# Even attention steps, DMA-filled key tiles and a shift split on GpSimd in a fused attention and expert kernel

### What is the reference?

```python
x = x + attention(layernorm(x), ctx, ctx)   # softmax(q k / sqrt(8)) v
h = layernorm(x)
s = sigmoid(h @ Wr.T + br)                  # 32 experts in 8 groups
gate = top_6(s within the 4 best groups), normalised, times 2.5
moe = sum over e of gate[:, e] * (relu(h @ W1[e].T) ** 2 @ W2[e].T)
x = x + relu(h @ Ws1.T) ** 2 @ Ws2.T + moe
```

### What was edited?

GpSimd now splits the shifts (`shifts`) and adds the attention residual. Padded key tiles are three instead of two. GpSimd multiplies out only those of batches 0 and 1; it clears the third once, and batches 2 to 7 get the four nonzero blocks of each half by DMA out of `k_hi`. The product that yields `k_parts` moves from GpSimd to ScalarE. Values are read from `v_all` with no copy. The attention loops are written out, and TensorE's side pieces (transposes, values) are given their own places among the eight steps. In the tail, the low parts of the shared weights stand behind the residuals.

```diff
-        k_pad = [sb(f"k_pad{n}", [P, KVH, KV4, P], F32R) for n in range(2)]
-        v_cur = [sb(f"v_cur{n}", [P, KV, VW]) for n in range(2)]
+        k_pad = [sb(f"k_pad{n}", [P, KVH, KV4, P], F32R) for n in range(KEY_TILES)]
...
+            def fill_keys(b):
+
+                chunk = [first <= b < end for first, end in KEY_PARTS].index(True)
+                tile = b % KEY_TILES
+                for half in range(KVH):
+                    sp.wait_ge(k_terms_ready, chunk + 1)
+                    if b < KEY_TILES:
+                        sp.wait_ge(k_pad_cleared, 1)
+                    else:
+                        sp.wait_ge(st_done, KV * (b - KEY_TILES) + KV4 * (half + 1))
+                    for k in range(KV4):
+                        rows = slice(k * ROWS, (k + 1) * ROWS)
+                        sp.dma_start(k_pad[tile][rows, half, k, :].bitcast(F32),
+                                     k_hi[rows, b, half * P:(half + 1) * P].bitcast(F32)) \
+                          .then_inc(k_pad_filled[tile][half], 16)
...
-            for j in range(-SHARED, SHARED):
+            for j in range(-SHARED, 0):
+                weights1(0, j)
+                weights2(0, j)
+            for b in range(2, B):
+                fill_keys(b)
+            for j in range(SHARED):
                 weights1(0, j)
                 weights2(0, j)
...
             def scores(b, p, n):
 
                 half, g = divmod(n, GROUP)
+                tile = b % KEY_TILES
+                if g == 0 and b < EARLY:
+                    pe.wait_ge(k_pad_ready, KVH * b + half + 1)
+                elif g == 0:
+                    pe.wait_ge(k_pad_filled[tile][half], 16 * KV4 * ((b - EARLY) // KEY_TILES + 1))
                 if g == 0:
-                    pe.wait_ge(k_pad_ready, KVH * b + half + 1)
                     pe.wait_ge(t1_copied, FILLS * b + half + 1)
                 wait_reuse(pe, s_reduced, KV * b + n - 1)
-                pe.matmul(ps[:, n % 2, :], qT[p][:, half, g, :], k_pad[p][:, half, :, :].rearrange("p k t -> p (k t)"),
+                pe.matmul(ps[:, n % 2, :], qT[p][:, half, g, :], k_pad[tile][:, half, :, :].rearrange("p k t -> p (k t)"),
                           start=True, stop=True).then_inc(s_done, 1)
 
...
                 pe.wait_ge(probs_ready, KV * b + KV4 * (half + 1))
-                cols = v_cur[p][:, :, :].rearrange("p h w -> p (h w)")
                 for k in range(KV4):
...
 
-            def attention(i, step, back=True, late=True, more=True):
-
-
-                b, p = 2 * i + step, step % 2
...
+            def attention(b):
+
+                p = b % 2
                 for n in range(KV):
                     scores(b, p, n)
-                    if back:
+                    if b > 0:
                         shifted_scores(b - 1, 1 - p, n)
-                    if back and n == 1:
+                    if n == (0 if b > 0 else 2):
+                        queries(b, p, 1)
+                    if b > 0 and n == 1:
                         shifted_queries(b - 1, 1 - p, 1)
-                    if late and n == 1:
-                        values(b - 2, p, 1)
-                    if n == 2:
-                        queries(b, p, 1)
-                    if late and n == 3:
+                    if b > 1 and n == 2:
+                        values(b - 2, 1)
+                    if b < B - 1 and n == (7 if b in (1, 2) else 3):
+                        queries(b + 1, 1 - p, 0)
+                    if b > 1 and n == 4:
                         turn_values(b - 2)
-                    if back and n == 5:
-                        values(b - 1, 1 - p, 0)
-                    if n == (KV - 2 if back else KV - 1):
-                        if more:
-                            queries(b + 1, 1 - p, 0)
+                    if n == (5 if b > 0 else 6):
                         shifted_queries(b, p, 0)
+                    if b > 0 and n == 6:
+                        values(b - 1, 0)
 
             pe.wait_ge(consts_loaded, 16)
             pe.wait_ge(cleared, 2)
             queries(0, 0, 0)
-            attention(0, 0, back=False, late=False)
-            attention(0, 1, late=False)
-            attention(1, 0)
-            with pe.Fori(*PAIRS_B) as i:
-                for step in (1, 2):
-                    attention(i, step)
-            attention(FINAL_B, 1, more=False)
+            for b in range(B):
+                attention(b)
 
             def turn_tokens(n):
...
@@ -474,17 +495,18 @@
             for n in range(KV):
                 shifted_scores(last_b, 1, n)
                 if n == 1:
-                    values(last_b - 1, 0, 1)
+                    shifted_queries(last_b, 1, 1)
                 if n == 2:
-                    shifted_queries(last_b, 1, 1)
+                    values(last_b - 1, 1)
                 if n == 3:
+                    pe.wait_ge(s_reduced, KV * B)
+                    turn_tokens(0)
+                if n == 4:
                     turn_values(last_b - 1)
-                if n == 5:
-                    values(last_b, 1, 0)
-            pe.wait_ge(s_reduced, KV * B)
-            turn_tokens(0)
+                if n == 6:
+                    values(last_b, 0)
             turn_tokens(1)
-            values(last_b, 1, 1)
+            values(last_b, 1)
             turn_values(last_b)
             pe.wait_ge(wr_ready, 1)
...
                 eng.wait_ge(q_norm_ready, end)
                 eng.activation(q_hi[:, first - DIRECT:end - DIRECT, :], xn[:, first:end, :], ACT.Copy).then_inc(q_hi_ready, 1)
 
-            def attention(i, step, late=True, more=True, splits=()):
-
-                b, p = 2 * i + step, step % 2
-                weights_of(b - 1, range(0, 2))
+            def attention(b):
+
+                p = b % 2
+                weights_of(b - 1, range(0, 1))
+                copy_queries(b, p, 1)
+                weights_of(b - 1, range(1, 2))
                 copy_shifted(b - 1, 1 - p, 1)
-                if late:
+                weights_of(b - 1, range(2, 3))
+                if b > 1:
                     values_of(b - 2)
-                weights_of(b - 1, range(2, 3))
-                copy_queries(b, p, 1)
-                weights_of(b - 1, range(3, 6))
-                for n in splits[1:]:
-                    q_hi_of(n - 1)
-                weights_of(b - 1, range(6, 7))
-                if more:
+                weights_of(b - 1, range(3, 4))
+                if 2 < b < B - 1:
                     copy_queries(b + 1, 1 - p, 0)
+                weights_of(b - 1, range(4, 5))
+                if b == 2:
+                    q_hi_of(1)
+                weights_of(b - 1, range(5, 6))
                 copy_shifted(b, p, 0)
-                weights_of(b - 1, range(7, KV))
-                for n in splits[-1:]:
-                    q_hi_of(n)
+                weights_of(b - 1, range(6, KV))
+                if b in (1, 2):
+                    copy_queries(b + 1, 1 - p, 0)
+                    q_hi_of(0 if b == 1 else 2)
 
             def w1_hi_of(i, j):
                 eng.wait_ge(w1_loaded[j % 2], 16 * (turn(i, j) + 1))
...
                 first, end = KEY_PARTS[n]
                 eng.wait_ge(k_loaded[0 if first < EARLY else 1], 16)
                 eng.activation(k_hi[:, first:end, :], krep[:, first:end, :], ACT.Copy).then_inc(k_hi_ready, 1)
+                eng.wait_ge(consts_loaded, 16)
+                eng.wait_ge(k_hi_ready, n + 1)
+                eng.activation(k_parts[:, first:end, :], k_hi[:, first:end, :].bitcast(F32), ACT.Copy, scale=coef) \
+                   .then_inc(k_less_ready, 1)
 
...
@@ -659,12 +688,8 @@
                 w2_hi_of(0, j)
             copy_queries(1, 1, 0)
             copy_shifted(0, 0, 0)
-            attention(0, 1, late=False, splits=(0,))
-            attention(1, 0, splits=(1, 2))
-            with eng.Fori(*PAIRS_B) as i:
-                for step in (1, 2):
-                    attention(i, step)
-            attention(FINAL_B, 1, more=False)
+            for b in range(1, B):
+                attention(b)
 
             def xT_hi_of(n):
...
 
             weights_of(B - 1, range(0, 2))
+            copy_shifted(B - 1, 1, 1)
+            weights_of(B - 1, range(2, 3))
             values_of(B - 2)
-            weights_of(B - 1, range(2, 3))
-            copy_shifted(B - 1, 1, 1)
-            weights_of(B - 1, range(3, 6))
-            weights_of(B - 1, range(6, KV))
+            weights_of(B - 1, range(3, 5))
             xT_hi_of(0)
+            weights_of(B - 1, range(5, KV))
             xT_hi_of(1)
             values_of(B - 1)
...
 
                 for n in ns:
+                    if n % KV4 == 0:
+                        wait_reuse(dve, shift_ready, KVH * (b - 1) + n // KV4 + 1)
                     dve.wait_ge(s_done, KV * b + n + 1)
...
                 if 4 + n < B:
                     queries(4 + n)
 
-            def attention(i, step, late=True, between=None):
-
```

(144 more changed lines are left out.)

### What does the profiler show before the change?

The page is one execution under the profiler, slowest core; times in us unless marked ns, Lnnn a source line. Parts: engine busy times, 40 slices in busy tenths (PEclk is TensorE's granted clock), DMA queues, the critical chain, the costliest instruction groups (busy, mean ns, idle before and its releaser), DMA issues.

```text
span 305.0 us, 4462 instructions
## 1 busy us (share of the span) xinstructions
PE 278.6 (91%) x1296; PEld 203.9 (67%) x1296; DVE 191.3 (63%) x338; ACT 189.9 (62%) x299; POOL 111.2 (36%) x154
## 2 busy tenths in 40 slices
PE   0398979999998898999999999999999999999894
PEld 0254545556554676778888888888888888888673
DVE  2999888788894779248355464453554645535554
ACT  2156867677777455577765766657657666576431
POOL 2796554344260318036332333233323332330220
PEclk9999999999999999999999999999999999999998
DMA  6700000000020101266545363363453543563103
GB/s 220 278 0 1 0 3 1 2 0 0 0 69 0 38 0 34 54 226 212 168 152 150 115 186 119 122 180 111 143 167 105 173 135 130 169 234 104 34 3 138
DMA packets 16269, 30.30 MB, mean 99 GB/s; under 512 B 2144, under 2 KB 10976, under 8 KB 16128
## 3 DMA queue, kind: packets, MB, share of 16 engines
q1 hardware_dynamic: 16112, 29.89, 31.2%
q10 hardware_dynamic: 144, 0.26, 0.2%
HBM read 28.96 MB, written 1.18 MB: 99 GB/s over the span
## 4 chain that ended last, share of the span: by engine, by line
PE 72%; DVE 18%; DMA 3%; ACT 3%; issue 3%; POOL 1%; DVEq 0%; SPq 0%; ACTq 0%; POOLq 0%
PE ps L465 27%; PE ps L435 25%; PE ps L344 5%; PE ps L312 5%; DVE shift L815 4%; PE ps L331 3%; PE ps L302 2%; PE ps L322 2%; DMA gate_bc<-gate_scratch 2%; DVE qsplit L822 2%; DVE qsplit L827 1%; DMA x_all<-x_in 1%; DVE act_lo L1040 1%; DVE xn L773 1%; PE ps L353 1%
## 5 line engine op out<-in xcount | busy, mean ns | idle before, releaser
L1040 DVE TENSOR_TENSOR act_lo<-act,act_hi 128x1024 fp32r<-128x1024 f32 x33 | 41.0, 1243 | 70.3 <-ACT act_hi L636 70.2
L465 PE MATMUL ps<-act_hi,w_hi 128*128 128x512 f32 x136 | 53.6, 394 | 1.8 <-DVE act_lo L1040 1.8
L1036 DVE TENSOR_TENSOR act<-probs,gate_bc 128x1024 f32<-128x1024 f32 x30 | 45.2, 1506 | 13.2 <-DMA gate_bc<-gate_scratch 9.9
L465 PE MATMUL ps<-act_lo,w_hi 128*128 128x512 f32 x136 | 53.3, 392 | 0.0
L465 PE MATMUL ps<-act_hi,w_lo 128*128 128x512 f32 x136 | 53.0, 389 | 0.0
L1125 POOL TENSOR_TENSOR w_lo<-w_raw,w_hi 128x256 fp32r<-128x256 f32 x32 | 30.3, 947 | 60.2 <-ACT w_hi L606 60.2
L435 PE MATMUL ps<-xT_hi,w_hi 128*128 128x512 f32 x128 | 50.9, 397 | 0.0
L435 PE MATMUL ps<-xT_lo,w_hi 128*128 128x512 f32 x128 | 50.6, 396 | 0.0
L435 PE MATMUL ps<-xT_hi,w_lo 128*128 128x512 f32 x128 | 50.6, 395 | 0.0
L1130 POOL TENSOR_TENSOR w_lo<-w_raw,w_hi 128x256 fp32r<-128x256 f32 x34 | 27.1, 796 | 61.3 <-ACT w_hi L611 61.3
L815 DVE TENSOR_REDUCE shift<-ps 128x4 f32<-128x512 f32 x64 | 42.9, 680 | 8.6 <-PE ps L312 8.3
(11 more groups left out here) (123 smaller groups left out, 367.2 us busy)
## 6 DMA issues: line engine op xcount, KB each, us to landing
gate_bc<-gate_scratch SPq DMA_DIRECT2D x30, 512.0 KB, 4.1
w_raw<-w_in SPq DMA_DIRECT2D x68, 128.0 KB, 2.1
v_all<-v_in SPq DMA_DIRECT2D x1, 1024.0 KB, 10.1
krep<-gate_scratch SPq DMA_DIRECT2D x2, 512.0 KB, 4.6
out<-x_all SPq DMA_DIRECT2D x4, 256.0 KB, 2.2
x_all<-x_in SPq DMA_DIRECT2D x1, 768.0 KB, 6.4
krep<-krep_in SPq DMA_DIRECT2D x1, 768.0 KB, 7.8
krep<-krep_in ACTq DMA_DIRECT2D x1, 256.0 KB, 4.4
```

The lines of the kernel that those rows point to most:

```text
L465: last = pe.matmul(ps[:, 2 * c + h, :], w[p][:, c, :], a[p][:, toks], start=first and k == 0, stop=final and k == 2)
L1036: dve.tensor_tensor(act[j % 2][:, :], hid[:, slot, :], gates, ALU.mult).then_inc(act_done, 1)
L1040: dve.tensor_tensor(act_lo[j % 2][:, :], act[j % 2][:, :], act_hi[j % 2][:, :].bitcast(F32), ALU.subtract) \
```

### How fast was the old version?

| | |
|---|---|
| time, median of three | 306.56 us |
| profiled execution: its own time, its span | 306.91 us, 305.0 us |
| PE, DVE, ACT, POOL busy over the span | 91%, 63%, 62%, 36% |
| attention: first scores to last shifted score | 13.3 to 95.4 us |
| granted TensorE clock in each 10 us up to 120 us | 1.00 |
| in the chain: one score (L312) or shifted score (L331) | 0.23 us |
| in the chain: four transposes of 128x128 (L302, L322, L353) | 0.44 us |
| in the chain: half of a batch's values (L344) | 0.99 us |
| in the chain: a score after values (64.34 us), after other transposes (66.37 us) | 0.43, 0.49 us |
| second shift split of batches 0, 1, 2 starts (L822, chain) | 20.9, 32.2, 42.3 us |
| maximum of one score tile (L815) | 0.68 us, 0.60 us back to back |
| ScalarE copy or exponential of 128x512 (L553, L558, L566, L572) | 0.60 us, 0.54 us back to back |
| split of the shifts on VectorE (L822 + L827), each 128x16, 28 to 82 us, mean | 0.59 + 0.34 us |
| the shortest split on VectorE (85.28 us) | 0.18 + 0.19 us |
| GpSimd arithmetic on 128x4 or 128x6 (L1109 to L1115) | 0.20 us |
| padded key tile on GpSimd (L1089), half a batch | 1.05 us |
| residual add on VectorE (L848), 128x256 | 0.42 us |
| GpSimd subtraction of 128x256 (L1125) | 0.74 us |
| chain from the last attention transpose to the router gate | 98.2 to 122.4 us |

### Did it help?

About level: a run takes 0.45% more time than it did.

The changed kernel takes 308.28 us, the median of 15 runs (306.3 to 309.12), against 306.56 us before; the ratio is 1.0045, 95% interval 1.0028 to 1.0063. It is slower, by about half a per cent. In the profiled executions the span goes from 305.0 to 305.9 us. Beside that, the time outside the span is 2.5 to 2.95 us in 12 of the 15 runs of the changed kernel, against about 1.8 us in the runs of the kernel before. What that part is made of, no trace shows. Over all runs the mean span is 305.41 us, against 304.99 us for the kernel before in the runs beside the experiments: 0.4 us more. So the larger part of the measured slow-down lies outside the span.

A forecast was written before the change was run, and what follows sets the result against it. TensorE was taken to bound the attention near 8.5 us a batch, the rest being the wait for the shifts. Gains of 3.5 and 3 us, less about 1 us in the tail, made 5.5 us: 301.1 us, between 298.0 and 304.8.

The forecast's parts named there:

- What bounds the attention: Steady attention batches: TensorE alone needs near 8.5 us of 9.39; batches 3 to 7 gain about 0.7 us each, 3.5 us.
- the wait for the shifts on VectorE: Attention: the rest of the 9.39 us batch above TensorE's 8.5; moving the split to GpSimd takes VectorE to about 7.
- the cast of 0.18 us: Attention shifts: VectorE's 16-column cast took 0.52 us while GpSimd multiplied a key tile, 0.18 us with GpSimd idle.
- Early batches: Start of the attention: batches 1 and 2, which took 11.3 and 10.1 us, gain some 3 us together.
- The tail: Behind the attention, up to the router: gives back about 1 us, through the last residual add and waiting weight loads.
- a residual add at 0.74 in place of 0.42 us: Tail, chain to the router: the last residual add costs 0.74 instead of 0.42 us.
- weight loads that wait: Tail: weight loads of expert 0 and 1 wait behind low parts placed after the residuals; ScalarE may stall.
- The experts behind it are TensorE's and do not change: Experts behind the tail: TensorE's work, forecast to stay the same, with no gain or loss.
- the way to slower: Late handovers and a late weight load hold the router up by 3 us, giving 308.5 us; chance of slower 0.07.
- late handovers on GpSimd: Attention, every half batch: GpSimd's handovers arrive late, behind its own copies; part of the case ending at 308.5 us.
- a late weight load: Tail: the late load holds up ScalarE and with it the router by 3 us; part of the 308.5 us case.

### Why was the prediction wrong?

**Main cause.** The attention gained 5.3 us, and the stage behind it gave back 6.2 us. In the profile, the last transposes of the attention moved from 98.24 to 92.92 us, and the start of the DMA that brings the gate's rows back, the last step before the experts need the gate, from 127.48 to 128.38 us. Two things did that together. GpSimd's long operations fell beside VectorE's short ones on the chain to the router's gate and held them up. TensorE ran out of other work meanwhile, and its clock fell to half behind each wait. By the two profiles, the held-up add for the group sums cost 2.1 us, the held-up normalisations 1.5 us, and the low clock 0.9 us behind the first wait and 1.4 us behind the second. With the low parts of the weights back in about their old order on GpSimd, and its 2.40 us subtraction made to wait for the router's sums, the changed kernel took 302.46 us, 4.3 us less than the kernel before, with the new attention untouched.

The forecast was 5.5 us less and the kernel took 1.7 us more, a miss of 7.2 us. By the two profiled executions the tail is 5.2 us of it and the attention 1.2 us. The rest, 0.8 us, is time outside the span, whose cause stays open. Over all runs the mean span grew by 0.4 us, from 304.99 to 305.41 us.

**What bounds the attention: right in kind.** The prediction read that TensorE needs about 8.5 us a batch, and that the wait for the shifts on VectorE made it 9.39. Afterwards a batch took 8.28 us. That is 1.1 us each, where 0.7 us was forecast. One figure was misread: the cast of 0.18 us was taken for one with GpSimd idle, but GpSimd was at work there on 128x4 operations; with GpSimd idle, at 89.79 us, it took 0.16 us.

**Early batches: wrong in size.** The prediction gave batches 1 and 2 together 3 us. From the second shift split of batch 0 to that of batch 2 they took 19.4 us in place of 21.3, so they gained 1.9 us. But batch 0, which the prediction put at nothing, lost 1.1 us: its second split started at 22.04 in place of 20.94 us. The first score of batch 3 also came 0.7 us later than before: TensorE stood still for 0.79 us ahead of it while ScalarE copied its queries, whose transposes now stand straight ahead of it. The product behind the key parts had moved from GpSimd to ScalarE, which now made key parts between 16.6 and 20.7 us, ahead of the copy of the next queries. TensorE waited 1.30 us for that copy and then ran at half speed, a score matmul in 0.76 us and not 0.47. In an execution in which that stretch ran at full speed, the first score of batch 3 came 1.4 us earlier. The prediction counted VectorE's relief there and not ScalarE's new load. Since the steady batches gave more, the attention's total was 5.3 us against 6.5 forecast. That miss is small.

**The tail: the step that failed.** It was priced at about 1 us given back, from a residual add at 0.74 in place of 0.42 us and weight loads that wait. Both happened: the add took 0.74 us, and ScalarE waited 3.44 us for a weight. That put GpSimd's work behind that weight, a low part and a square of 128x512, beside VectorE's normalisations in the second norm. Measured by the profiles, the tail gave back 6.2 us. The sum left out three things.

- *GpSimd beside VectorE.* The late normalisations held TensorE up for 1.93 us in place of 0.42, and the add for the group sums took 2.28 in place of 0.19 us. The prediction had read just this hold-up in the attention, from a cast that took 0.52 us under a key product and 0.18 without. It did not ask where else the two engines would now meet. With the subtraction alone delayed, the kernel took 305.08 us, 3.2 us less than as changed. With the order of the low parts alone restored it took 306.55 us.
- *The order of two operations that had been apart by nothing.* These are that add and GpSimd's 2.40 us subtraction. In the kernel before, the subtraction started 0.02 us before that add ended. After the change the subtraction started as long behind TensorE's last matmuls on the late logits as before (4.3 us), but VectorE took up those logits 0.34 us later behind them, and the add fell 0.18 us behind the start of the subtraction.
- *TensorE's clock.* "The experts behind it are TensorE's and do not change" holds for the work, not for its speed at the start. TensorE finished its other work at 118.4 us, waited 3.51 us, and was granted 0.50 of its clock. With 14 matmuls that nothing reads in that wait, its transposes and the next six matmuls took 2.46 us in place of 3.89. The kernel took 305.4 us, 2.9 us less than as changed, of which 1.8 us lie in the span. Since the held-up add took 2.28 us in that run as well, the clock is a cost of its own, on top of the hold-up that made the wait long enough.

The Trainium skill's page "GPSIMD Engine Reference", section "1. Specifications", says that GpSimd's interfaces to SBUF are shared with VectorE, and that they contend with VectorE instructions that have two SBUF inputs or run in a mode that uses two ports. The runs agree on the add, which has two such inputs and was held up. The eight group maxima have one, and in the kernel with the delayed subtraction all eight ran in 0.66 us, nearly all of it while the subtraction was under way. The normalisations and the cast of 16 columns (0.52 us beside a key product) read one tensor, the normalisations with scalars for each token beside it, and were held up too; whether the two-port mode is the reason, no run shows.

**What the way to slower missed.** The prediction named late handovers on GpSimd and a late weight load, ending at 308.5 us. That time is near what was measured. Part of that nearness is chance, as the time outside the span is in it. Of its two reasons only the second took part, and by another path: the late weight did not hold the router up through ScalarE, but moved GpSimd's work beside the second norm. The handovers were on time, with the two operations that split the shifts at 0.21 + 0.24 us and TensorE without a gap through the steady batches.

**Left open.** The time outside the span rose by 0.7 us on average in the runs of the changed kernel (1.8 to 2.5 us); it was 1.8 to 1.9 us in all runs with the unread matmuls. Nothing in a trace says why. Nor do they say why VectorE started the late logits' add 0.4 us after they were ready. That delay stood in the changed kernel and in all five edited ones, and not in the kernel before, and without it the add would have stood ahead of the subtraction as before.

### What carries over to other kernels?

A gain upstream moves everything behind it against everything else: list the pairs on VectorE and GpSimd that stand close together on the chain that follows, and fix the order of a long one behind a short critical one with a wait, which cost 0.53 us here and returned 3.2. If a stage in front of a serial chain is shortened, ask what TensorE still has to do during the chain. When its work runs out earlier, the idle time grows, and the work behind it may start at half the clock, which cost 1.4 us at one place here.

### What did the runs show of the hardware?

- An add of 128x32 on VectorE, 0.19 us alone, took 2.28 us beside a GpSimd subtraction of 128x1024 that had started 0.18 us earlier. It ended with it.
- The recorded clock is not the whole story of TensorE's speed. From 22.5 to 26 us the changed kernel's profiled execution has a granted clock of 1.00 in the record, yet a score matmul took 0.76 us there and four transposes 0.85 us, against 0.47 and 0.44 us in an execution of the kernel with 8 and 14 unread matmuls, which is the same up to there. In a third the record had 0.50 for the same stretch. The Trainium skill's page "TensorE: Matmul & The Clock Gate", section "What's actually happening", has the array at one of two speeds, 1.2 or 2.4 GHz. The transposes' 0.85 and 0.44 us fit those two, also where the record does not show the lower one.
- 48 DMAs of 16 KB each that filled key tiles inside the attention landed in a median of 1.8 us and showed up in no wait of the steady batches.
